# Two tiles of x on ScalarE's DMA queue, two of the first four normalisations on ScalarE, and the first transpose moved ahead

**Trace summary.** One profiled execution on the slowest core, in us unless ns is written; L12 is line 12 of the kernel. 1 busy time (PEld: TensorE's weight loads), 2 busy tenths in 40 slices (PEclk: granted clock), 3 DMA queues, 4 the chain that ended last, 5 costly groups with the idle time before them and its releaser, 6 DMA issues.

```text
span 169.2 us, 2483 instructions
## 1 busy us (share of the span) xinstructions
PE 162.5 (96%) x858; PEld 125.6 (74%) x858; DVE 110.0 (65%) x258; ACT 77.7 (46%) x162; POOL 86.6 (51%) x115
## 2 busy tenths in 40 slices
PE   6799999999999999999999999999999999999992
PEld 2265568986566867565578898898988989889982
DVE  3946587815572477856424898776766677767763
ACT  3015484359915455465211881552542515437620
POOL 2866699700102259256992369999244292537000
PEclk9999999999999999999999999999999999999999
DMA  5999999899999999955200920000101010010105
GB/s 156 323 363 409 420 381 427 327 285 275 231 200 201 213 207 250 235 182 178 118 5 7 384 116 0 0 0 0 66 2 62 0 62 4 12 52 0 62 0 186
DMA packets 7811, 27.07 MB, mean 160 GB/s; under 512 B 1628, under 2 KB 1904, under 8 KB 5880
## 3 DMA queue, kind: packets, MB, share of 16 engines
q1 hardware_dynamic: 6648, 20.63, 33.5%
q0 software_dynamic: 864, 6.29, 18.5%
q10 hardware_dynamic: 288, 0.01, 0.1%
HBM read 24.78 MB, written 2.14 MB: 159 GB/s over the span
## 4 chain that ended last, share of the span: by engine, by line
PE 88%; DMA 5%; DVE 2%; SPq 1%; issue 1%; ACT 1%; DVEq 0%; ACTq 0%
PE bank L1133 26%; PE bank L1061 26%; PE bank L1149 5%; PE bank L1151 5%; PE bank L1150 5%; DMA ring<-wmod_dram 5%; PE bank L1112 4%; PE bank L1170 3%; PE bank L1007 2%; PE bank L1075 2%; PE bank L1042 2%; PE bank L1098 1%; PE bank L1014 1%; PE bank L984 1%; PE bank L1031 1%
## 5 line engine op out<-in xcount | busy, mean ns | idle before, releaser
L1061 PE MATMUL bank<-HT,WQ 128*128 128x512 f32 x192 | 49.3, 402 | 0.5 <-ACT HT L515 0.2
L1061 PEld LDWEIGHTS bank<-HT,WQ 128*128 128x128 f32 x192 | 34.7, 188 | 13.3 <-issue 3.6
L515 ACT ACTIVATE bank<-bank,mods 128x128 f32<-128x128 f32 (+1 forms) x39 | 17.0, 485 | 21.3 <-PE bank L1042 21.3
L1133 PE MATMUL bank<-MW_hi,ql 128*128 128x512 f32 x64 | 25.0, 391 | 0.0
L767 DVE SCALAR_TENSOR_TENSOR sig<-bank,bqs,et 128x512 f32<-128x512 f32 x16 | 12.0, 749 | 17.2 <-ACT et L559 17.2
L557 ACT ACTIVATE et<-bank,bqs 128x512 f32<-128x512 f32 x16 | 11.0, 684 | 23.4 <-PE bank L1061 23.3
L1149 PE MATMUL bank<-WQ,HT 128*128 128x328 f32 x64 | 21.2, 331 | 0.0
L1151 PE MATMUL bank<-WQ,HT 128*128 128x328 f32 x64 | 20.0, 313 | 0.0
L426 POOL DMA_DIRECT2D wosum<-wo_dram x6 | 5.4, 925 | 25.9 <-DMA wosum<-wo_dram 25.9
L1150 PE MATMUL bank<-HT 128*128 128x328 f32 x48 | 15.0, 312 | 0.0
L886 DVE TENSOR_TENSOR et<-bank,gate_rep 128x512 f32<-128x512 f32 x8 | 5.5, 690 | 13.6 <-PE bank L1133 13.6
(11 more groups left out here) (142 smaller groups left out, 330.9 us busy)
## 6 DMA issues: line engine op xcount, KB each, us to landing
wosum<-wo_dram POOLq DMA_DIRECT2D x6, 1024.0 KB, 11.3
ring<-wmod_dram SPq DMA_DIRECT2D x4, 1024.0 KB, 11.5
x_sb<-x_dram SPq DMA_DIRECT2D x8, 256.0 KB, 6.8
ring<-wmod_dram SPq DMA_DIRECT2D x4, 512.0 KB, 8.4
wosum<-wo_dram SPq DMA_DIRECT2D x2, 1024.0 KB, 11.4
ring<-rscr SPq DMA_DIRECT2D x2, 1024.0 KB, 5.6
out_dram<-x_sb SPq DMA_DIRECT2D x7, 256.0 KB, 2.0
ring<-fw_dram SPq DMA_DIRECT2D x2, 655.0 KB, 12.4
```

Source lines behind the costliest of these rows:

```text
L515: return act.activation(dst, src, ACT.Identity, bias=shift, scale=scale)
L1061: ins = pe.matmul(q_bank(u)[:, :], WQ[:, w, h, k, :], HT[:, b, half, k, :], start=(half == 0 and k == 0 and w == 0), stop=(half == 1 and k ...
L1133: ins = pe.matmul(o_bank(t)[:, :], lhs, MW[w][:, h, :], start=(h == 0 and a == 0 and w == 0), stop=(h == HEADS - 1 and a == 1))
```

**Old kernel.**

| | before |
|---|---|
| time, median of 3 runs (lowest to highest) | 171.45 us (170.89 to 173.38) |
| time of the profiled execution | 171.82 us |
| span of the profiled execution in the trace | 169.2 us |
| TensorE busy | 162.5 us, 96% |
| VectorE busy | 110.0 us, 65% |
| GpSimd busy | 86.6 us, 51% |
| ScalarE busy | 77.7 us, 46% |
| granted TensorE clock, 2 to 20 us | 1.00 |

**Task.**

```python
mod = (_silu(L0_c) @ L0_wmod).reshape(L0_c.shape[0], 6, 1, -1)
sa, ca, ga, sb, cb, gb = (mod[:, 0], mod[:, 1], mod[:, 2], mod[:, 3], mod[:, 4], mod[:, 5])
...
h = _layernorm(x, axis=-1) * (1 + ca) + sa
x = x + ga * _L0_attn_ref(h, Wq, bq, ..., Wo, M, z)      # sig_q = elu(h @ Wq.T + bq) + 1; num / den; @ Wo.T
h = _layernorm(x, axis=-1) * (1 + cb) + sb
x = x + gb * _L0_ffn_ref(h, ...)
return x
```

**Patch.** The transfers of x tiles 2 and 3 are issued on ScalarE's queue, behind the one of c. GpSimd makes minus mean times reciprocal root for tiles 1 and 3 (`shift1`), and ScalarE normalises these two tiles with it; VectorE keeps tiles 0 and 2. On TensorE the transpose of tile 0 stands ahead of the rows of piece 0, and that of tile 2 ahead of the transpose of piece 0. The waits of the transposes are counted anew.

```diff
+        hn_act, shift1_ready = sem("hn_act"), sem("shift1_ready")
...
-            for t in range(TPB):
+            for t in range(2):
                 sp.dma_start(x_sb[:, t, :], x_d[t]).then_inc(x_in[t], 16)
             load_piece(0)
...
-            rstd(0, 0, 0, 2)
-            rstd(1, 0, 2, TPB)
+            def shift1(t):
+
+                pool.wait_ge(rstd_ready, t // 2 + 1)
+                pool.tensor_scalar(rs[:, 0, 2, t:t + 1], mv[:, 0, t, 0:1], -1.0, rs[:, 0, 1, t:t + 1], ALU.mult,
+                                   ALU.mult).then_inc(shift1_ready, 1)
+
+            for i in range(2):
+                rstd(i, 0, 2 * i, 2 * i + 2)
+                shift1(2 * i + 1)
...
             act.dma_start(cin[:, :, :], c_d).then_inc(c_in, 16)
+            for t in range(2, TPB):
+                act.dma_start(x_sb[:, t, :], x_d[t]).then_inc(x_in[t], 16)
             act.dma_start(bqs[:, 0, :], bq_d).then_inc(bq_in, 16)
...
+            def ln1_apply(t):
+                act.wait_ge(shift1_ready, t // 2 + 1)
+                act.activation(ln_tile(t), x_sb[:, t, :], ACT.Identity, bias=rs[:, 0, 2, t:t + 1],
+                               scale=rs[:, 0, 1, t:t + 1]).then_inc(hn_act, 1)
+
+            ln1_apply(1)
+            ln1_apply(3)
             act.wait_ge(mask_ready, 1)
             act.wait_ge(t_done, TPB)
...
             apply(0)
-            apply(1)
             apply(2)
             piece_evac(0)
-            apply(3)
             piece_finish(0)
...
-                pe.wait_ge(hn_ready, t + 1)
+                if t >= TPB:
+                    pe.wait_ge(hn_ready, t - 1)
+                elif t % 2:
+                    pe.wait_ge(hn_act, t // 2 + 1)
+                else:
+                    pe.wait_ge(hn_ready, t // 2 + 1)
...
-                pe.wait_ge(hn_ready, TILES + t + 1)
+                pe.wait_ge(hn_ready, TILES + t - 1)
...
+            ln1_transpose(0)
             piece_rows(0)
-            ln1_transpose(0)
             ln1_transpose(1)
+            ln1_transpose(2)
             piece_transpose(0)
-            ln1_transpose(2)
             ln1_transpose(3)
             piece_rows(1)
```

**Predicted.** The first 12 us were taken as bound by the wait for the second piece of the modulation weights. A 0.11 us gap plus 0.2 us of earlier issue, about 0.3 us off 171.45, gave 171.2 us, range 170.2 to 172.2 us.

**Effect.** Slower: a run takes 0.95% more time than it did.

The changed kernel took 172.89 us (median of 20 executions, 171.88 to 176.13), the kernel before 172.16 us (20 executions beside it, 170.89 to 174.38). The ratio is 1.0095, with a 95% interval of 1.0069 to 1.0122: slower by a little under 1%, some 1.6 us (0.0095 times 172.16). All ratios here compare fast executions alone, those no more than 1.5% above the fastest of their kernel, and so differ from the ratio of the medians, which take in every execution (here 172.89 to 172.16, 1.0042).

What follows compares the result with a forecast made beforehand.

Steps and rivals of the forecast that it cites:

- 0.1 us of a gap before the queries: Start of the kernel: the 0.11 us gap before the first query matmuls (12.15 to 12.26 us), counted as gain.
- 0.2 us of the earlier issue: Weight pieces issued two issues, about 0.9 us, earlier on SyncE's queue; only 0.2 us of it counted as gain.
- the same bytes still lie ahead of the second piece: Second piece's transfer: unchanged bytes ahead and DMA engines at 9 tenths, so only 0.2 us of about 0.9 us counted.
- tile 3 normalised at about 9.7 us: x tile 3, normalised on ScalarE, should be ready at about 9.7 us instead of just before 10.21 us.
- the transposes ended near 10.3 us: TensorE's x transposes should end near 10.3 us, 0.9 us earlier than the 11.25 us of before.
- each added GpSimd operation: Two small GpSimd operations more on the way to tile 3's normalisation, each taken as about 0.2 us.
- the x transposes end only 0.26 us ahead of the second piece's rows: Kernel before: the last x transpose ends at 11.25 us, the second piece's eight small matmuls start at 11.51 us.
- ScalarE's normalisation: Applies of tiles 1 and 3 moved from VectorE to idle ScalarE, at about 0.815 us for a like apply.
- The strongest way to the other side: x tiles 2 and 3 share engines with first pieces; tile 3 or second piece about 1 us later, 172.4 us; no own chance.

**Why the prediction was wrong.**

The forecast was 171.2 us with a range of 170.2 to 172.2 us, against 171.45 us for the kernel before, and so a very small gain; that the time would stay within 2% of the kernel before had a chance of 0.96. It stayed within 2%, but the measured time of 172.89 us lies above the range, and the ratio of 1.0095 (1.0069 to 1.0122) goes the other way.

The main cause: x tiles 2 and 3 lost their place ahead of the weights. Before, all transfers stood in one order on SyncE's queue, x first. On ScalarE's queue tile 3 shares the DMA engines with the 512 KB pieces issued beside it, and lands at 8.68 us, where its statistics had begun at 6.34 us before. The first query matmuls start at 14.10 us instead of 12.26 us, and TensorE has no gap from 24 to 80 us in which to make that up. With these two transfers moved and nothing else changed, the kernel took 1.0089 (1.0048 to 1.0129) of the time before; with the two transfers put back and all the rest of the change left in, 0.9999 (0.9957 to 1.0040). The forecast's sum had no term for this: it added up 0.1 us of a gap before the queries and 0.2 us of the earlier issue, both as gains.

Point by point:

- The forecast held that the same bytes still lie ahead of the second piece, so that only 0.2 us of its earlier issue count. That was low: in the changed kernel the piece landed near 10.3 us instead of 11.46 us, and with tile 3 put back ahead of the pieces it had landed by 10.94 us. It was also asked of the wrong transfer: what changed was how much was moved beside tile 3, and that was not counted.
- The forecast had tile 3 normalised at about 9.7 us and the transposes ended near 10.3 us. This is the step that failed. It took the landing times of x from the trace of before, though the change moves those very transfers. Measured, tile 3 was normalised at 12.37 us (11.56 plus 0.81) and the transposes ended at 13.09 us (12.43 plus 0.66). With the transfers put back, the last transposes began at 10.68 us and ended at 11.28 us (0.60 later), still about 1 us behind the estimate of 10.3 us. There tile 3 was normalised at 10.38 us, no earlier than the 10.18 us of before. The forecast gave each added GpSimd operation about 0.2 us; they took 0.53 and 0.52 us, and the first stands ahead of the second reciprocal root, which ended at 8.91 instead of 8.35 us.
- The forecast read that the x transposes end only 0.26 us ahead of the second piece's rows. Right, and it was the warning: with so little to spare, nearly all of the 2.37 us (6.34 to 8.71) by which the statistics of tile 3 came late had to show. 1.84 us of it did. The forecast took the piece's rows alone for what the queries wait on; the first chunk of HT, which needs tile 3, ended only 0.03 us before those rows (12.12 and 12.15 us).
- The forecast gave ScalarE's normalisation about 0.815 us, on an engine that is idle there. Right: 0.81 us. The two GpSimd operations and the longer ScalarE pass cost nothing that the end shows (the ratio of 0.9999 above).
- The strongest way to the other side was named in the forecast, tile 3 sharing the engines with the pieces, and priced at about 1 us and 172.4 us. The mechanism is the one that happened; its size was low (the statistics of tile 3 started 2.37 us later) and its time lay outside the stated range. An estimate could have been had from the trace of before. From 2.5 to 3 us its two queues had 87 and 96 packets, in like numbers, for 0.16 MB on SyncE's and under 0.01 MB on ScalarE's. Between 4 and 6 us it moved 0.72 MB. If two queues go on in like numbers of packets and one has packets twice as large, x gets a third of that, 0.24 MB in 2 us, less than the 0.26 MB of one tile. This is worked out afterwards; 0.16 MB were measured from 4.5 to 6.5 us.
- TensorE's new order has no term in the forecast, and shows none: with the old order back and the rest of the change left in, the ratio was 1.0083 (1.0040 to 1.0126), beside 1.0095.

The two other parts do shorten the way from the late tile a little. From the start of tile 3's statistics to the first query it takes 5.83 us with the transfers moved alone (7.91 to 13.74 us), and 5.39 us in the whole change (8.71 to 14.10 us). One profile of each does not show that the time gains by it.

**What to carry to other kernels.**

A transfer that is moved to another queue can be issued as early as before (here at 1.64 instead of 2.09 us) and still loses its place: what is issued on the first queue now runs beside it, and here the queue with the larger rows took the larger part. Before moving one, ask which transfer will now share with it and how much slack its user has, and don't read its landing from the old trace. Here it was safe to keep what is needed first ahead of the large transfers; with tile 3 back there and only tile 2 on ScalarE's queue the ratio was 0.9980 (0.9943 to 1.0018).

**What the runs showed of the hardware that was not expected.**

- Two queues active together had packets in like numbers (81 and 104 from 4.5 to 6.5 us, 210 and 213 from 6 to 8 us), though their sizes differed, so from 4.5 to 6.5 us the one with rows of about 2 KB moved 0.16 MB and the other 0.41 MB. The Trainium skill, "DMA: Bandwidth & Descriptors", "Issuing engines are not separate DMA queues", says that transfers started by several engines interleave on the same DMA engines. The trace agrees: in this stretch ScalarE's queue took 26.2% of the engines' time and SyncE's 74.5%, where SyncE's alone had filled it before (104.8% by the profile's count). Whether a second queue changes the total is open: this stretch moved 285 GB/s with two queues and 331 GB/s with one, but from 2 to 10 us it was 330 beside 301 GB/s (means of four stretches).
- Executions of one kernel, the one before included, lie in groups about 2 us apart. In the four profiled executions of an upper group four VectorE multiplies of 128x512 took 3.59 or 3.60 us in all, in the four of a lower one 2.49 or 2.50 us, and a following addition took 1.76 or 1.77 us instead of 0.96 to 1.42 us. With the transfers moved alone, a first run had four executions, all of an upper group, and gave 1.0173; the second, with twelve of both groups, gave 1.0089.
- The difference between the groups is in one of these multiplies: it took 1.77 to 1.79 us, where the other three, and all four in a lower group, took 0.68 or 0.69 us. In all four upper profiles a GpSimd subtraction of the same shape had started 0.04 to 0.21 us ahead of this fourth multiply. In three of the lower profiles it started 0.4 us or more behind it, and in one 0.01 us ahead, where the subtraction took the longer time instead. The later addition overlaps a second GpSimd subtraction in the same way, and the two together (about 1.1 and 0.8 us) make up most of the 2 us. This is read from eight profiles and was not tested by an edit; what brings the engines into one order or the other stays open.

The subtraction of an upper profile, in the kernel with the four tiles back on SyncE's queue:

```profile
98.90 1.29 POOL L428 TENSOR_TENSOR ql<-sig,WQ 128x512 fp32r<-128x512 f32 x1 [1.67 <-ACT WQ L574]
```

And the one of the changed kernel, in a lower profile:

```profile
100.34 1.84 POOL L428 TENSOR_TENSOR ql<-sig,WQ 128x512 fp32r<-128x512 f32 x1 [1.67 <-ACT WQ L576]
```
